# Score items behind both products, residual tiles beside the last quads, and an earlier start of the shared expert in an attention and mixture-of-experts block

**Profiler page.** The page is one execution under the profiler, slowest core; times in us unless marked ns, Lnnn a source line. Parts: engine busy times, 40 slices in busy tenths (PEclk is TensorE's granted clock), DMA queues, the critical chain, the costliest instruction groups (busy, mean ns, idle before and its releaser), DMA issues.

```text
span 928.5 us, 19170 instructions
## 1 busy us (share of the span) xinstructions
PE 853.2 (92%) x6675; PEld 663.3 (71%) x6675; DVE 580.9 (63%) x1120; ACT 516.2 (56%) x786; POOL 455.7 (49%) x696
## 2 busy tenths in 40 slices
PE   5999898989899999889879999999899999999993
PEld 4765555555555445479768888888799999999992
DVE  6766767777777888467464455444366665656552
ACT  3335655555556666778623333333277777777761
POOL 4123434343435554669206678311647366169751
PEclk9979999999999999999799999999999999999997
DMA  5755454646354754200002324101432243111330
GB/s 201 230 185 181 141 187 128 207 127 206 105 193 138 207 163 130 59 12 2 1 1 91 102 86 160 51 24 40 154 133 90 87 143 123 55 36 56 131 97 8
DMA packets 65434, 103.88 MB, mean 112 GB/s; under 512 B 11197, under 2 KB 44222, under 8 KB 64448
## 3 DMA queue, kind: packets, MB, share of 16 engines
q1 hardware_dynamic: 58800, 72.22, 25.9%
q0 software_dynamic: 6544, 30.45, 9.3%
HBM read 58.51 MB, written 40.18 MB: 106 GB/s over the span
## 4 chain that ended last, share of the span: by engine, by line
PE 71%; DVE 14%; issue 4%; SPq 4%; ACT 2%; POOL 2%; DMA 1%; POOLq 0%; ACTq 0%; DVEq 0%
PE ps L1472 15%; PE ps L1404 12%; DVE negmax L981 6%; PE ps L1186 5%; PE ps L1347 4%; PE ps L1332 4%; PE ps L1286 3%; PE ps L1194 3%; PE ps L1482 3%; PE ps L1483 3%; PE ps L1457 3%; PE ps L1485 2%; DVE negmax L983 2%; PE ps L1428 2%; PE ps L1427 2%
## 5 line engine op out<-in xcount | busy, mean ns | idle before, releaser
L816 ACT ACTIVATE arena<-ps 128x1024 f32<-128x1024 f32 (+1 forms) x192 | 166.3, 882 | 79.9 <-PE ps L1332 78.4
L981 DVE TENSOR_REDUCE negmax<-ps 128x2 f32<-128x768 f32 (+1 forms) x128 | 138.2, 1082 | 52.9 <-PE ps L1291 52.5
L1472 PE MATMUL ps<-w_split,xh 128*128 x456 | 124.8, 381 | 0.4 <-issue 0.4
L623 POOL TENSOR_TENSOR idle<-zeros 128x1 f32<-128x1 f32 x128 | 24.7, 193 | 183.5 <-ACT arena L816 183.2
L1404 PE MATMUL ps<-sx_hi,w_split 128*128 128x512 f32 x320 | 102.4, 402 | 9.9 <-DVE sx_lo L1075 9.9
L1332 PE MATMUL ps<-q_st,k_st 50*128 50x256 f32 (+3 forms) x512 | 92.3, 387 | 14.2 <-DVE negmax L981 10.7
L1286 PE MATMUL ps<-k_st,q_st 48*128 48x256 f32 (+3 forms) x512 | 97.3, 391 | 0.7 <-DVE negmax L981 0.4
L1472 PEld LDWEIGHTS ps<-w_split,xh 128*128 128x128 f32 x456 | 82.4, 188 | 13.3 <-issue 0.9
L1286 PEld LDWEIGHTS ps<-k_st,q_st 48*128 48x128 f32 x512 | 51.1, 187 | 57.0 <-ACT arena L816 26.3
L1347 PE MATMUL ps<-arena 128*32 128x512 f32 (+3 forms) x1024 | 89.6, 445 | 2.1 <-ACT arena L807 0.4
L625 POOL TENSOR_SCALAR_AFFINE_SELECT arena<-arena 128x512 f32<-128x512 f32 x128 | 81.2, 634 | 0.1
(11 more groups left out here) (177 smaller groups left out, 2074.0 us busy)
## 6 DMA issues: line engine op xcount, KB each, us to landing
qk_parts<-parts SPq DMA_DIRECT2D x32, 512.0 KB, 3.6
raw<-in_w_sets POOLq DMA_DIRECT2D x7, 2176.0 KB, 9.2
q_st<-qk_parts SPq DMA_DIRECT2D x64, 128.0 KB, 2.5
k_st<-qk_parts SPq DMA_DIRECT2D x64, 128.0 KB, 2.7
arena<-rows_rest SPq DMA_DIRECT2D x38, 129.0 KB, 2.1
arena<-rows_in SPq DMA_DIRECT2D x38, 128.0 KB, 2.2
arena<-in_x SPq DMA_DIRECT2D x8, 512.0 KB, 4.6
q_st<-qk_parts SPq DMA_DIRECT2D x64, 64.0 KB, 2.5
```

The source lines that it names most:

```text
L816: act.activation(dst, ps[:, s_slot(s):s_slot(s) + 2, 0:n * w], ACT.Exp, scale=SCALE).then_inc(exped, 1)
L981: v.tensor_reduce(nm[:, :, r, i:i + 1], src, AX_X, ALU.max, negate=True).then_inc(max_found, 1)
L1472: mm = pe.matmul(up_banks[:, a:b], xp[:, k], w_split[:, bass.ds(at + low + k * UP + a, b - a)], start=k == 0 and i == 0, stop=k == KD - 1 ...
```

**Timings so far.**

| | before |
|---|---|
| median of 3 runs | 929.78 us |
| profiled execution | 930.25 us, span 928.5 us |
| mean granted TensorE clock | 0.976 |
| busy: TensorE, VectorE, ScalarE, GpSimd | 853.2, 580.9, 516.2, 455.7 us |
| first product of the shared expert | 453.2 us |
| `L1404`, up products of the shared expert: idle before | 9.9 us, ended by `DVE sx_lo L1075` |
| `L664` and `L662`, splits of the shared weights | 16, between the tiles |

**Computes.**

```python
x = _layernorm(x + attention(x))       # x: 8 x 512 x 256 fp32, 16 heads of 16, causal
x = _layernorm(x + ffn(x))             # shared SwiGLU expert (I = 704) + one of 7 experts
# attention
q, k, v = (split_heads(x @ w + b) for w, b in ((w_q, b_q), (w_k, b_k), (w_v, b_v)))
scores = einsum('bhsd,bhtd->bhst', q, k) / sqrt(16); scores = where(causal, -inf, scores)
out = einsum('bhst,bhtd->bhsd', softmax(scores), v) -> rows;  return out @ w_o + b_o
# ffn
shared = silu(x @ sw1.T) * (x @ sw3.T) @ sw2.T
probs = sigmoid(clip(x @ router_w.T + routing_bias, -50, 50)); p, sel = top_1(probs)
switched = p * swiglu(x, ew1[sel], ew2[sel], ew3[sel])     # per token
total = clip(0.5 + p + 1e-8, 0.5, 2.0)
return 0.5 / total * shared + switched / total
```

**Change tried.**

- In a step the second score product (and on ScalarE the exponential, on VectorE the maximum) now comes ahead of the item; on VectorE the transposes and reciprocals of the quad's output come last.
- Tile steps 0 to 19 now follow attention steps 193 to 212, one each; before, tile steps 0 to 5 followed steps 200, 202, 205, 207, 208 and 209. The first 8 transposes use bank 7; the logits start at tile step 15, up to two tiles per step.
- `o_rows` and `o_norm` lie in a spare part of `res`, so that the space of `w_split` is free in the quads: the shared weights are loaded in turns 22 and 23 of 6 steps and split in two pieces per turn from turn 24 on.
- The high and low parts of the first 512 tokens and the first two of the shared chunks are made between the last tile steps. `low_group(1)` stands ahead of the routing.
- At the start four memsets of all 128 partitions take the place of eight of 32, and `turn(b + 1)` comes in the middle of `project(b)`.

```diff
-        place[0] = 0
-        o_rows = carve(S)
-        o_norm = [carve(S) for _ in range(2)]
-        assert place[0] <= 2 * KD * S
...
-        place[0] = SCRATCH
+        place[0] = stacks_at
...
         res = sb("res", [P, RT, RW])
+        spare = res[:, TT:RT].rearrange("p t c -> p (t c)")
+        o_rows, *o_norm = [spare[:, i * S:(i + 1) * S] for i in range(3)]
...
-        place[0] = SCRATCH + 3 * RING * D
+        place[0] = SCRATCH
...
             return 2 * (2 * s % 3 if s >= S_LAG else s % 2)
         def s_slot(s):
-            return 2 * ((2 * s + 1) % 3 if s < UNITS else 1 + s % 2)
+            return 2 * ((2 * s + 1) % 3 if s < UNITS else 2 * (s % 2))
...
+        LOGITS_FROM, X1_ALONE = 15, 8
+
+        def x1_bank(T):
+            return 4 + T % 2 if T >= X1_ALONE else 7
+
         def tile_step(body, s):
-            body(lambda lag: s - lag if 0 <= s - lag < TT else None)
-
-        def tile_rounds(body):
+            body(lambda lag, n=TT: s - lag if 0 <= s - lag < n else None)
+
+        def logits_by(s):
+
+            return min(2 * max(s + 1 - LOGITS_FROM, 0), max(s - LOGIT_LAG + 1, 0))
+
+        def tile_rounds(body, then=None):
             for s in range(len(FIRST_STEPS), TT + LOGIT_LAG):
                 tile_step(body, s)
+                if then:
+                    then(s)
...
-        ITEM_BANK, SHARED_AT = 7, 23
+        ITEM_BANK, SHARED_AT = 7, 22
         item_steps = {U + step + ITEM_PERIOD * (b - LATE - 1): (b, i) for b in range(LATE + 1, B)
                       for i, step in enumerate(ITEM_STEPS)}
         assert len(ITEM_STEPS) == KD + 4 + 2
         def batches(turn, project):
+            turn(0)
             for b in range(LATE):
-                turn(b)
-            for b in range(LATE):
-                project(b)
-                if b + 2 <= LATE:
-                    turn(b + 2)
+                project(b, turn)
...
+        FIRST_STEPS = range(UNITS + 1, STEPS)
...
+            def split_shared(i):
+                a, b = (n * SLOT // CUTS for n in (i % CUTS, i % CUTS + 1))
+                high, low = w_split[:, a:b], w_split[:, SLOT + a:SLOT + b]
+                if i == 0:
+                    pool.wait_ge(shared_in, 16 * CUTS)
+                if i == CUTS:
+                    pool.wait_ge(split_step, 1)
+                if i < CUTS:
+                    some = pool.tensor_tensor(high, raw_shared[:, a:b], zeros[:, 0:1].broadcast_to([P, b - a]), ALU.add)
+                else:
+                    some = pool.tensor_tensor(low, raw_shared[:, a:b], high.bitcast(F32), ALU.subtract)
+                if i == CUTS - 1:
+                    some.then_inc(split_step, 1)
+                if i == 2 * CUTS - 1:
+                    some.then_inc(split_done, 1)
+
             def split_set(w):
                 at = w % 2 * WBUF
@@ -599,9 +621,12 @@
                     pool.wait_ge(v_projected, 2 * B)
                     for m in range(4):
                         pool.wait_ge(parts_stored[m], 16 * B)
-                if s % U == 0 and SHARED_AT <= s // U < SHARED_AT + CUTS // 2:
-                    for i in range(2):
-                        load_shared(2 * (s // U - SHARED_AT) + i)
+                if s % U == 0 and SHARED_AT <= s // U < SHARED_AT + 2:
+                    for i in range(CUTS // 2):
+                        load_shared(CUTS // 2 * (s // U - SHARED_AT) + i)
+                turn, r = divmod(s - (SHARED_AT + 2) * U, U)
+                if 0 <= turn < CUTS and r in (0, 2):
...
-            def project(b):
+            def project(b, turn):
                 if b == 0:
                     act.wait_ge(bias_in, 16 * 2)
                 for m in range(4):
+                    if m == 2:
+                        turn(b + 1)
                     high_part(b, m, 2 + m)
                 if b == 0:
                     swap_tables()
...
+            def split_tails():
+                act.wait_ge(split_done, 1)
+                for low in range(2):
+                    both = w_split[:, low * SLOT:low * SLOT + UPW].bitcast(F32).rearrange("p (k a i) -> p k a i", k=KD, a=2)
+                    act.activation(w_tail[:, low], both[:, :, :, I - LAST:I], ACT.Copy).then_inc(tail_copied, 1)
...
                     act.wait_ge(x1_turned, T + 1)
-                    act.activation(x1T[:, T], ps[:, 4 + T % 2, 0:D].rearrange("p (k n) -> p k n", k=KD), ACT.Copy
+                    act.activation(x1T[:, T], ps[:, x1_bank(T), 0:D].rearrange("p (k n) -> p k n", k=KD), ACT.Copy
                                    ).then_inc(x1T_copied, 1)
+                if at(0) == TT // 2:
+                    act.wait_ge(x1T_copied, NT)
+                    split_group(0)
+                if at(0) == TT // 2 + NT:
+                    split_tails()
...
                     wait(act, m_placed, 32 * g)
                     act.activation(m_rows[:], ps[0:NPART * QH * NT, 7, 0:P], ACT.Copy).then_inc(m_copied, 1)
-                if (n := late_piece(s)) is not None and n < 4:
-                    high_part(LATE, n, LATE_BANKS[n])
-                if item := item_at(s):
-                    b, i = item
-                    if i < KD:
-                        high_rows(b, i, ITEM_BANK)
-                    elif i < KD + 4:
-                        high_part(b, i - KD, ITEM_BANK)
                 if (g := quad_at(s, O_COPY)) is not None:
                     act.wait_ge(pv_done, NT * (g + 1))
                     wait(act, o_split, g)
@@ -814,18 +822,19 @@
                     wait(act, pv_done, NT * (g - 1) + j + 1 if g else 0)
                     dst = probs[j].rearrange("p (f r) n -> p f r n", f=2)[:, :, r:r + n].rearrange("p f r n -> p f (r n)")
                     act.activation(dst, ps[:, s_slot(s):s_slot(s) + 2, 0:n * w], ACT.Exp, scale=SCALE).then_inc(exped, 1)
+                if (n := late_piece(s)) is not None and n < 4:
+                    high_part(LATE, n, LATE_BANKS[n])
+                if item := item_at(s):
+                    b, i = item
+                    if i < KD:
+                        high_rows(b, i, ITEM_BANK)
+                    elif i < KD + 4:
+                        high_part(b, i - KD, ITEM_BANK)
...
             act.wait_ge(x1T_copied, TT)
-            act.wait_ge(split_done, 1)
             for g in range(B):
-                split_group(g)
-                if g == 0:
-                    for low in range(2):
-                        both = w_split[:, low * SLOT:low * SLOT + UPW].bitcast(F32).rearrange("p (k a i) -> p k a i", k=KD, a=2)
-                        act.activation(w_tail[:, low], both[:, :, :, I - LAST:I], ACT.Copy).then_inc(tail_copied, 1)
+                if g:
+                    split_group(g)
                 if g == 0:
                     act.wait_ge(logits_clipped, 1)
                     act.activation(route[2], route[1], ACT.Sigmoid).then_inc(probs_made, 1)
...
             for q in range(NQ):
-                for f in range(2):
-                    some = v.memset(k_st[q][HALF * f + HALF // 2:HALF * (f + 1)].bitcast(F32), 1.0)
-                some.then_inc(ones_rows, 1)
+                v.memset(k_st[q].bitcast(F32), 1.0).then_inc(ones_rows, 1)
...
             def residual(at):
-                if at(0) == 0:
-
-                    v.wait_ge(v_ready, QUADS)
+                if at(0) == TT // 2 + 1:
+                    low_group(0)
...
             def step(s):
-                if (g := quad_at(s, O_BACK)) is not None:
-                    v.wait_ge(o_scaled, g + 1)
...
                         low_part(b, i - KD, ITEM_BANK)
                     else:
                         keep_v(b, i - KD - 4, ITEM_BANK)
+                if (g := quad_at(s, O_BACK)) is not None:
+                    v.wait_ge(o_scaled, g + 1)
...
             for g in range(B):
-                low_group(g)
+                if g > 1:
+                    low_group(g)
                 for c in range(CH):
                     shared_chunk(g, c)
                     if g and c == 3:
                         add_shared(g - 1)
                 if g == 0:
+                    low_group(1)
                     choose_expert()
                     place_tokens()
...
-            def project(b):
+            def project(b, turn):
                 if b == 0:
                     pe.wait_ge(wqkv_low, KD)
                 pe.wait_ge(xT_low, KD * (b + 1))
                 for m in range(4):
+                    if m == 2:
+                        turn(b + 1)
...
```

On TensorE:

```diff
-                if at(PROJ_LAG) == 0:
-
-                    pe.wait_ge(exped, UNITS)
                 if (T := at(PROJ_LAG)) is not None:
                     pe.wait_ge(attT_low, T + 1)
...
                 if (T := at(X1_LAG)) is not None:
+                    if T == 0:
+                        pe.wait_ge(m_copied, QUADS)
                     pe.wait_ge(x1_made, T + 1)
-                    wait(pe, x1T_copied, T - 1)
+                    if T == X1_ALONE:
+                        pe.wait_ge(exped, UNITS)
```

(172 more changed lines are left out.)

**After the run.** New time over old: 1.0093, so slower.

| | before | after |
|---|---|---|
| median, first comparison (5 runs each) | 929.78 us | 940.26 us |
| median of the executions that the ratio compares | 928.75 us | 937.35 us |
| ratio, 95% interval | | 1.0093 [1.0062, 1.0124] |
| ratio when run again | | 1.0051 [1.0015, 1.0087] |
| span in the profile | 928.5 us | 934.5 us |

The change made the kernel 0.5 to 0.9% slower. The profile after is of an execution of the second comparison, of 936.19 us.

What follows compares the result with a forecast made beforehand. The prediction took TensorE to bound the kernel nearly everywhere, busy 853.2 of 928.5 us. Gains of 4 + 12 + 4.5 + 2.5 = 23 us, less 1 us, gave 908 us, 80% range 894 to 921.

Steps and rivals of the forecast that it cites:

- 4 us in the quads: In the quads: items behind both score products bring exponentials forward, but uncover waits for maxima; about 4 us gained.
- 12 behind them: Behind the last quads: twenty tile steps beside them instead of six, two shared chunks filling the end; 12 us gained.
- 4.5 in the routing: After the ranks: two chunks run while TensorE waited for routing and `sx_lo`; about 4.5 of 6 us gained.
- 2.5 at the start: At the start: four memsets leave a chain of eight, until the weights' arrival becomes the limit; 2.5 us gained.
- less 1: Deduction from the summed gains: 1 us lost to products that meet a busy VectorE.
- some 8 of it: Behind the last quads: some 8 us of TensorE idle time recovered, part of the 12 us.
- 4 us of clock: Behind the last quads: 4 us gained from TensorE's granted clock, part of the 12 us.
- The strongest way to the other side: 32 quads each lose 0.8 us to products awaiting maxima or masks behind GpSimd's splits: 25 us, near 932; slower had 0.04.

**Why the prediction was wrong.**

The forecast was 908 us, from 4 us in the quads, 12 behind them, 4.5 in the routing and 2.5 at the start, less 1. Measured were 936 to 937 us, 0.5 to 0.9% more than before. The main cause of the loss is that tile steps among the last exponentials make ScalarE load a table twice per step: with the square roots of those tiles left out, and 14 loads with them, the kernel took 922.35 us instead of 936.06.

- **The step that failed: 12 us gained behind the quads.** The prediction moved tile steps under the attention steps and counted ScalarE's tile work as unchanged. It looked at how busy the engine was, not at which functions alternate on it. Each tile has a square root and each attention step an exponential; the trace of the changed kernel shows `ACT_TABLE_LOAD` of 1.283 us ahead of either, 15 loads in this stretch against 1 before. Fourteen extra loads are 18.0 us of the engine everything waited for, and leaving them out gave 13.7 back. With nothing but the tile steps put back late, the kernel took 919.51 us: the early tile steps cost 16.5 us, where they were forecast to gain most of the 12.
- **The 12 us were also near the most that there was.** The two stretches named for it show 4.0 us of TensorE idle (1.32 of 5 us and 2.70 of 13) and 2.9 us lost to the clock (13 us at a mean of 0.78). From 380 to 453 us the kernel before has 8.5 us of idle in all, and the forecast took some 8 of it, although it said that TensorE could not gain all.
- **Early tiles showed no gain even without loads.** With late tiles the last exponential starts at 379.7 us, with early tiles and no root at 390.0: 10.3 us later, since the last seven exponentials come 2.53 us apart instead of 1.03. The stretch from there to the third shared chunk is 9.6 us shorter (70.1 against 79.7). From 380 to 400 us with early tiles and no root, ScalarE is busy 16.09 and TensorE 15.69 of 20 us: neither is full. The chain of waits there passes in each step from an exponential through GpSimd (a mask of 0.58 us and a tile's low part of 0.62), six projection products of TensorE (0.99), VectorE (0.42) and ScalarE to the next exponential. That these hand-overs are why the overlap is worth nothing was argued from the trace, not tested; nor did a run have early tiles without roots and with one tile's logits per step.
- **The clock.** The prediction counted 4 us of clock as gained. The logits, begun late and made two tiles per step to catch up, instead held TensorE at 0.50: 27 us of the tile rounds with late tiles. With late tiles, one tile's logits per step took the kernel from 919.5 to about 912 us (two executions, 911.39 and 912.14, on another chip; the intervals overlap a little), and in the trace of a third execution, whose quads ran at half clock, the clock was at 0.50 for 3.4 us of the rounds and the stretch from the last exponential to the third shared chunk was 68.8 us instead of 79.7. In the changed kernel itself this share was not measured by a time of its own; its trace shows 24 us at half clock in the rounds, and with the logits taken out of the rounds the clock there was 1.00 from 424 us on.
- **What the rest of the change was worth.** With late tiles and one tile's logits per step, all other parts in place, the kernel took 0.9765 of before, close to the forecast of 908 us. So the parts that moved nothing onto ScalarE's exponentials gave about what was hoped for the whole; the early tile steps and the doubled logits took it back. That this total agrees with the forecast is luck in part: the quads gave 11 us where 4 were forecast.
- **The quads: right in direction, mis-sized.** The items behind both products alone took the kernel before to 918.39 us, 0.9884 of before. That is 11 us where 4 were forecast. In the wait list TensorE's wait for exponentials (26.3 us) went almost whole, and VectorE's transposes no longer stand in front of the next maximum. But the idle time ahead of the same weight loads for which the trace names no releaser rose from 25.7 to 59.8 us, so the wait list alone does not prove which of the moved orders gave the gain; TensorE's busy time does show its size, 191.46 us from 100 to 300 us instead of 182.49. With GpSimd's splits in the quads as well (late tiles) it is 10.8 us from the first exponential to the last instead of 13.1, so the splits, with whatever else differs there, cost some 2 us. The fear that products would wait for maxima did not come true to any size: TensorE's waits of the second products for maxima were 13.3 us before and 13.2 with the new order.
- **The routing: right, but part was opened elsewhere.** VectorE's `sx_lo` held TensorE for 6.2 us and does so no more, where 4.5 were forecast; from the third shared chunk to the end it is 461.3 us after and 467.7 before, 6.4 less. But with two chunks made early, the third waits until ScalarE has loaded the tables of the sigmoid and the SiLU and the first chunk's product is made, 5.3 us of TensorE idle in the changed kernel.
- **The start: right, a little less.** The chain now begins with the weights' transfer, done at 7.36 us; VectorE splits them at 8.26 instead of 10.22 us, and the first exponential comes 1.6 us earlier, where 2.5 were forecast.
- **The sum.** In the profiles the last exponential is 13.5 us later (about 12.4 us gained by the order and the start, 25.9 lost by the early tile steps), the stretch to the third chunk 1.1 us shorter, the rest 6.4 us shorter: 6.0 us, the 934.5 against 928.5.

The strongest way to the other side was named as maxima and GpSimd's splits costing each quad 0.8 us, for a time near 932 us. The quads got faster, so that a slower result was foreseen for the wrong cause.

The Trainium skill, "ScalarE: Activation LUTs", section "Table sets: the hidden batching unit", says that exponential and square root are in different sets and advises to do all calls of one set before switching. The trace agrees: the kernel before does so and has one load at that place, the changed kernel alternates and has 15. Its section "What ACT_TABLE_LOAD costs" gives 1283 ns for the load, as measured here, and 1380 ns more for a drain at every switch. The trace does not show the drain: ScalarE ends an activation at 379.20 us, loads at 379.22 and exponentiates at 380.52, and 14 loads gave back 13.7 us, about 1.0 each; here the measurement decides.

**What to carry to other kernels.**

Before work is laid beside other work on ScalarE, list the functions on both sides: if they need different tables, each alternation costs a load of 1.28 us on that engine, and a step with one root and one exponential pays two. Split a change of several parts and time them: here one part was worth 11 us and another cost over 16, and together they looked like a small loss. Work that catches up in bunches was not neutral for TensorE here: the same logits cost some 8 us less when they were spread, one tile's per step, among the longer products.

**What the runs showed that was not expected.**

- TensorE at 27.30 of 27.30 us busy had its clock at 0.50 throughout (late tiles, 408.5 to 435.8 us; two tiles' logits per step up to 427). Busy time counts short products (7 columns) behind weight loads like any other. In a block of 128 of them alone, from 448.2 us on, with TensorE busy 9.85 us from 440 to 450, the granted clock fell to 0.50 within 3 us and four took some 0.76 us on average (24.33 us for 32 tiles) instead of 0.44.
- A memset of 128 partitions (1024 elements each) took VectorE 912 ns, and so did one of 32 partitions, so that four could replace eight.
- A tile step with two tiles' logits at half clock (3.41 us) takes more than twice the 1.52 us of a step in the kernel before at full clock, since it also has twice the logits; with one tile's logits at half clock it takes 2.56 us.
